# Centred weights for the node norms, shared bodies between the hops, and other tables of steps, in a fused four-layer graph network on one Trainium2 core

## The chip, the cores and the metric

The kernel is one program on one of the cores of a Trainium2 chip. TensorE (PE in the profile), VectorE (DVE), ScalarE (ACT), GpSimd (POOL) and SyncE (SP) each run an instruction stream of their own and wait for each other by semaphores. The metric is the device time of one execution in microseconds (us). All data is 32-bit floating point, but for indices.

## The reference, cut to what matters

There are 100000 nodes with 128 features and 25000 edges, sorted by destination. Four graph layers follow each other, and after each the result is added to the layer's input and normalised over the features:

```python
def _layernorm(x, axis=-1, eps=1e-05):
    m = jnp.mean(x, axis=axis, keepdims=True)
    v = jnp.var(x, axis=axis, keepdims=True)
    return (x - m) / jnp.sqrt(v + eps)
...
    x = _layernorm(x + _L0_gnn_ref(x, src, dst, edge_weight, ...))   # three graph convolutions, each with a batch norm
    x = _layernorm(x + _L1_gnn_ref(x, ...))   # x @ w_self.T + b_self + mean over edges of (x @ w_neigh.T)[src]
    x = _layernorm(x + _L2_gnn_ref(x, ...))   # four graph convolutions, three with gelu, the last with a layer norm
    x = _layernorm(x + _L3_gnn_ref(x, ...))   # two SAGE layers, 128 -> 256 -> 128, relu between
```

A node that no edge ends at gets nothing from its neighbours. For such nodes the first layer adds one constant row to x, the second `x @ w_self.T + b_self`, the third one constant row, and the fourth two matrix products with a relu between. Nearly all nodes pass through four layer norms without a gather.

## The kernel before, in words

The kernel treats edges and nodes apart. A **hop** is one gather over edges with the work on the gathered rows: 25 units of 8 tiles of 128 edges. The **node pipeline** computes all 100000 rows as if no edge ended there: 98 units of 1024 rows. At the end the stage `edge_nodes` computes the rows at which an edge does end and writes them over.

In order of time there are a setup, three hops with batch norm statistics (h0 to h2), then the **chain** of seven hops h3 to h9 with the node pipeline beside it (1420 to 4531 us in the profile), then `edge_nodes`. The seven hops: h3 (norm, product, bias), h4 (norm, own product, gelu), h5 and h6 (weight, product, gelu), h7 (weight, product with centred weights, a norm with affine), h8 (norm with an add), h9 (SAGE product, bias).

A hop is a list of steps, and each step belongs to one engine: `gather` on POOL issues 8 indirect DMAs (L905), `weigh` on ACT scales the gathered tiles (L1055), `turn` and `product` on PE transpose and multiply (L853, L859), `total` on DVE sums over edges of one destination by a scan (L1230), `biased` and `affine` are DVE's (L1255, L1271, L1274), `shift` is a POOL addition at h7's end (L926), `gelu` is ACT's (L1134), `store` and `load` are SP's DMAs. The node pipeline has steps of the same kind: `add0` on POOL adds the first constant row (L1399), `dst_gather` on POOL fetches rows for `edge_nodes` (L1425), `root` on ACT takes the square root of four variances at once (L1574), `scale` on DVE takes the reciprocal (L1594) and forms the bias n_nm of the norm from mean and reciprocal (L1596), `apply3` and `apply4` on ACT apply scale and bias tile by tile (L1320), `copy3` copies the turned rows out of PSUM (L1540), `hidden0`, `hidden1` and `second` are the SAGE layers on PE (L1482, L1489, L1493) in one PSUM bank pair, `relu0` and `relu1` on ACT stand between them (L1561), `sum1`, `sum2`, `sum3` and `stats1` on DVE add and take statistics (L1606 to L1637, L794).

Time is cut into **bodies**. In each body every step of the hop is done for one edge unit, and in every second body each step of the node pipeline for one node unit. The order of instructions on an engine is written by hand: a table PLAN gives for each step of a hop how many bodies it lags (the first number) and its position within the body (the second), and NODE_ORDER gives positions of the node steps beside each hop. `run` (L103) writes out the bodies, four to a period, and turns the steady part into a loop, except on POOL, where all is written out. `segments` (L1668) makes one block for a list of hops: each engine runs the bodies of one hop, then those of the next. On POOL and SP a wait for the last store of the previous hop stands at each boundary. Two blocks make up the chain, h3 to h5 and h6 to h9, and all engines meet between them. The hops take 31, 31, 29, 29, 29, 29 and 28 bodies, 206 in all.

`paired(nm, ...)` in the following functions addresses n_nm; `hold` counts a semaphore up ahead of each DMA; `stored` waits for a hop's stores.

Of the kernel before, what the change touches and what calls it, by code (L numbers as in the profile page):

```python
# [71 lines left out]
def first(i):  # L72
    return isinstance(i, int) and i == 0
# [29 lines left out]
def run(eng, n_bodies, steps, unrolled=False):  # L103
# [48 lines left out]
    for b in range(best[1] * PERIOD, n_bodies):  # L152
# [14 lines left out]
        "gather": (1, 1.64), "root_h": (1, 1.98), "scale_h": (1, 4.83), "biased": (4, 7.09), "turn": (1, 9.7),  # L167
        "load": (0, 10.41), "new_x": (1, 11.13), "product": (3, 12.73), "store_x": (1, 13.68), "store": (4, 15.85),
        "before_norm": (0, 17.35), "total": (1, 19.2),
    },  # L170
    ("ln_self", "gelu"): {
        "load": (0, 0.01), "root_h": (1, 0.98), "self_turn": (0, 2.33), "turn": (3, 4.6), "gelu": (4, 4.7),
        "scale_h": (1, 5.47), "store": (4, 5.47), "self_copy": (0, 6.23), "total": (3, 8.4), "new_x": (1, 8.83),
        "before_norm": (0, 9.52), "self_product": (0, 12.1), "scale_x": (2, 17.12), "product": (3, 18.13),
        "biased": (3, 18.21), "store_x": (1, 18.24), "gather": (0, 18.36),
    },
# [8 lines left out]
    ("ln_add", "scale"): {  # L185
        "scale_h": (1, 2.83), "total": (2, 4.12), "gather": (0, 5.02), "root_h": (1, 5.19), "out_rows": (3, 6.02),
        "turn": (2, 6.32), "new_x": (1, 7.44), "product": (2, 13.87), "load": (0, 14.59), "store": (3, 15.8),
        "before_norm": (0, 17.92), "store_x": (1, 18.1),
    },
    ("sage", "bias"): {  # L190
        "sage_relu": (1, 2.36), "hidden": (1, 3.36), "product": (2, 8.26), "message": (1, 9.67), "biased": (2, 10.11),
        "total": (1, 13.41), "sage_turn": (0, 13.76), "gather": (1, 14.04), "load": (0, 15.1),
        "sage_copy": (0, 19.14), "store": (2, 19.68),
    },
    "nodes": {
# [18 lines left out]
        "product0": 0.87, "store": 1.09, "apply3": 1.21, "copy3": 1.33, "stats1": 3.81, "load": 4.2, "sum2": 5.09,  # L214
        "sum3": 5.31, "turn3": 6.29, "turn0": 6.53, "hidden0": 7.8, "hidden1": 7.95, "relu0": 8.45, "add0": 9.47,
        "second": 10.61, "root": 13.61, "scale": 14.45, "dst_gather": 14.79, "copy0": 15.26, "sum1": 16.28,
        "dst_store": 17.45, "relu1": 18.12, "apply4": 19.99,
    },
    ("ln_self", "gelu"): {
# [4 lines left out]
    },  # L224
    ("weight", "gelu"): {
# [4 lines left out]
    },  # L230
    ("weight", "affine"): {
# [4 lines left out]
    },  # L236
    ("ln_add", "scale"): {
# [14 lines left out]
def gnn_stack(nc, A, out):  # L252
# [59 lines left out]
    with ExitStack() as ctx:  # L312
# [1355 lines left out]
        def segments(segs, more=False):  # L1668
# [22 lines left out]
            with nc.Block() as block:  # L1691
# [219 lines left out]
```

## Time and profile before

| | us |
|---|---|
| runs, not profiled | 5122.57, 5126.48, 5126.98 (median 5126.48) |
| profiled execution | 5114.93 |
| its span | 5113.1 |

| engine | busy us | share of the span |
|---|---|---|
| PE | 3507.5 | 69% |
| DVE | 3669.7 | 72% |
| ACT | 2657.7 | 52% |
| POOL | 3054.7 | 60% |

No engine is near its limit over the whole span, so the shares say little by themselves. The stages have different limits, and each has to be read by its own window. A way to measure the pace of a stage is the start time of an instruction that stands once in each node unit, such as POOL's L1399: the difference between its first and last start in a window, divided by the number of steps between, is the period of one node unit and of two edge units. By the windows of the program's stages the hops of the chain run from about 1420 (h3), 1861 (h4), 2326 (h5), 2716 (h6), 3088 (h7), 3579 (h8) and 3979 (h9) to 4531 us.

### The profile page before, as it was taken

The page shows a single profiled execution, that of the slowest core. Times are in us where ns is not written, and L with a number is a line of the kernel's source. Part 1 is how long each engine was busy: PE and PEld are TensorE (multiplying, and loading weights), DVE is VectorE, ACT ScalarE, POOL GpSimd, SP SyncE. Part 2 cuts the span into 40 slices and gives each one's busy share as a digit, 9 for nine tenths or more (in the row PEclk, how much of TensorE's full clock was granted, in tenths as well). Part 3 has the DMA queues.
Part 4 walks back from the last instruction along what each step waited for, and adds up shares of the span by engine and source line. Part 5 has one row for each costly group of instructions (what it writes and reads, how often), then busy time and mean ns, then how long its engine had stood idle before and what let it go on. Part 6 is the DMA issues. An engine that isn't in the chain of part 4 may idle for free. (4 is left out here: it accounts for less than half of the span.)

```text
span 5113.1 us, 65771 instructions
## 1 busy us (share of the span) xinstructions
PE 3507.5 (69%) x18160; PEld 2604.2 (51%) x18160; DVE 3669.7 (72%) x6762; ACT 2657.7 (52%) x5630; POOL 3054.7 (60%) x2734
## 2 busy tenths in 40 slices
PE   0884444434437778787877887666787999958876
PEld 0332443333435556665665665555566566536654
DVE  7885545545579979987776877898888455458884
ACT  0001545545525558876776875444777444425554
POOL 0763757767676636636756766665775444416665
PEclk9997666656568789998888898777888999979988
DMA  3321323433344535543333432222555333235552
GB/s 121 106 92 32 103 91 118 128 100 125 121 147 168 168 118 172 184 138 109 123 119 98 134 125 79 93 93 89 182 192 171 102 106 105 93 109 182 181 170 77
DMA packets 238513, 634.43 MB, mean 124 GB/s; under 512 B 60749, under 2 KB 91306, under 8 KB 237409
## 3 DMA queue, kind: packets, MB, share of 16 engines
q1 hardware_dynamic: 152920, 477.53, 26.3%
q0 software_dynamic: 81536, 152.95, 11.1%
q10 hardware_dynamic: 3856, 1.64, 0.1%
q8 instruction: 81, 1.33, 0.1%
q14 instruction: 120, 0.98, 0.1%
HBM read 374.85 MB, written 258.59 MB: 124 GB/s over the span
## 5 line engine op out<-in xcount | busy, mean ns | idle before, releaser
L905 POOL DMA_INDIRECT raw<-tab_z,slot_idx x588 | 684.6, 1164 | 284.9 <-issue 172.6
L794 DVE BATCH_NORM_STATS2 n_st<-n_u 128x6 f32<-128x256 f32 x1960 | 694.8, 418 | 29.3 <-POOL n_u L1399 8.9
L905 POOL DMA_INDIRECT raw<-tab_g,slot_idx x588 | 586.7, 998 | 197.8 <-issue 171.3
L859 PE MATMUL wide<-w_L_gnn_W,agg 128*128 128x128 f32 x2352 | 439.9, 364 | 263.8 <-DVE agg L1230 256.6
L859 PEld LDWEIGHTS wide<-w_L_gnn_W,agg 128*128 128x128 f32 x2352 | 418.4, 274 | 306.5 <-DVE agg L1230 262.2
L1399 POOL TENSOR_TENSOR n_u<-n_xin,c_row 128x1024 f32<-128x1024 f32 x98 | 230.7, 2354 | 548.0 <-PE wide L853 545.3
L1320 ACT ACTIVATE n_x<-n_u,n_nm,n_rs 128x128 f32<-128x128 f32 x980 | 390.0, 480 | 191.6 <-DVE n_nm L1596 180.8
L1230 DVE TENSOR_TENSOR_SCAN agg<-same,agg,wide 128x1024 f32<-128x1024 f32 (+1 forms) x192 | 440.0, 2292 | 67.6 <-PE wide L1041 50.2
L1493 PEld LDWEIGHTS wide<-ws,n_hT 128*128 128x128 f32 x3136 | 442.8, 229 | 79.1 <-issue 79.1
L1482 PE MATMUL wide<-n_x3T,ws 128*128 128x512 f32 x784 | 410.0, 656 | 89.8 <-ACT n_x3T L1540 86.8
L1493 PE MATMUL wide<-ws,n_hT 128*128 128x128 f32 x3136 | 461.4, 317 | 0.0
L905 POOL DMA_INDIRECT raw<-tab_a,slot_idx x392 | 378.3, 965 | 138.0 <-issue 113.7
L1561 ACT ACTIVATE n_hT<-wide,b_col 128x512 f32<-128x512 f32 x392 | 267.8, 686 | 274.7 <-PE wide L1482 270.6
L853 PE MATMUL wide<-ident,raw 128*128 128x128 f32 x784 | 148.5, 351 | 375.1 <-DMA raw<-tab_z,slot_idx 357.8
L1320 ACT ACTIVATE n_out<-n_u,n_nm,n_rs 128x128 f32<-128x128 f32 x980 | 389.1, 482 | 12.0 <-DVE n_nm L1596 6.0
L1606 DVE TENSOR_TENSOR n_u<-wide,n_x 128x1024 f32<-128x1024 f32 x98 | 120.0, 1224 | 297.3 <-PE wide L1493 287.2
L853 PEld LDWEIGHTS wide<-ident,raw 128*128 128x128 f32 x784 | 120.2, 182 | 393.2 <-issue 247.5
L853 PE MATMUL wide<-ident,n_x 128*128 128x128 f32 x980 | 157.2, 313 | 221.2 <-ACT n_x L1320 127.8
L1568 ACT ACTIVATE n_xT<-wide 128x1024 f32<-128x1024 f32 (+1 forms) x123 | 124.8, 1014 | 334.5 <-PE wide L853 322.1
L698 PE MATMUL wide<-low,hot 128*128 128x512 bf16 x1176 | 272.4, 381 | 36.1 <-DVE low L651 36.1
L1482 PEld LDWEIGHTS wide<-n_x3T,ws 128*128 128x128 f32 x784 | 142.9, 204 | 292.7 <-ACT n_hT L1561 116.1
L859 PE MATMUL wide<-wsC,n_xT 128*128 128x128 f32 x1960 | 273.6, 299 | 19.8 <-ACT n_xT L1568 19.8
(241 smaller groups left out, 8384.7 us busy)
## 6 DMA issues: line engine op xcount, KB each, us to landing
xinh<-xs_x SPq DMA_DIRECT2D x120, 512.0 KB, 5.0
n_xin<-in_x_dram SPq DMA_DIRECT2D x98, 512.0 KB
out_dram<-n_out SPq DMA_DIRECT2D x98, 512.0 KB
tab_z<-outr SPq DMA_DIRECT2D x72, 512.0 KB
xs_x<-xnew SPq DMA_DIRECT2D x72, 512.0 KB, 3.0
tab_a<-outr SPq DMA_DIRECT2D x72, 512.0 KB, 2.7
tab_g<-outr SPq DMA_DIRECT2D x72, 512.0 KB, 2.7
xinh<-tab_a SPq DMA_DIRECT2D x48, 512.0 KB, 3.9
```

Of the source, the lines that this page charges most:

```text
L698: last = pe.matmul(bank[2 * n + h][:, :], hot[l][:, n, h * P:(h + 1) * P], low[l][:, min(n, 1), :], start=False, stop=False, skip_group_ch ...
L794: return dve.bn_stats(st[:, pair, :], src[:, j:j + 2, :].rearrange("p t f -> p f t"))
L853: last = pe.transpose(dst[:, j * P:(j + 1) * P], src[:, j, :], ident[:, :])
L859: last = pe.matmul(dst[:, j * P:(j + 1) * P], lhs[:, j, :], rhs, start=True, stop=True)
L905: pool.indirect_dma_start(out=raw[p][:, j, :], out_offset=None, in_=self.table, in_offset=bass.IndirectOffsetOnAxis(ap=column(self.idx, u. ...
L1230: dve.tensor_tensor_scan(flat(agg[p], nt), same[:, bass.ds(u.no * UE, nt * P)], src, start, ALU.mult, ALU.add).then_inc(Q("summed"), 1)
L1320: last = act.activation(dst[:, j, :], src[:, j, :], ACT.Identity, bias=n_nm[p][:, at:at + 1], scale=n_rs[p][:, at:at + 1])
L1399: pool.tensor_tensor(n_u0[:, :, :], n_xin[:, :, :], over(c3_row), ALU.add).then_inc(Q("u0_ready"), 1)
L1482: pe.matmul(psB0[:, c * GE:(c + 1) * GE], ws1[:, c * P:(c + 1) * P], flat(n_x3T)[:, h * GE:(h + 1) * GE], start=True, stop=True).then_inc( ...
L1493: last = pe.matmul(psB0[:, j * P:(j + 1) * P], n_hT[c][:, j, :], ws2[:, c, :], start=False, stop=(c == 1), skip_group_check=True)
L1561: act.activation(flat(n_hT[c])[:, h * GE:(h + 1) * GE], psB0[:, c * GE:(c + 1) * GE], ACT.Relu, bias=b1_col[:, c:c + 1]).then_inc(Q("hT_re ...
L1568: act.activation(flat(n_xT, nt), psA[:, 0:nt * P], ACT.Copy).then_inc(Q("xT_ready"), 1)
```

## The change

The change has three parts.

First, weights and biases of the node pipeline are centred in the setup: from each row of the product matrices wsC and ws2, of the biases and of the constant row of the third layer the mean over the features is taken off. The result of each layer's addition then has mean zero, so the norm needs only its scale. On DVE `scale` ends with the reciprocal, n_nm is left out, and on ACT `apply` becomes a copy with a scale. `edge_nodes` keeps the old form.

Second, all seven hops stand in one block, and the last body of a hop is also the first body of the next: positions of the old hop are halved into 0 to 10, those of the new one into 10 to 20. The gather (POOL) and load (SP) of a hop's first unit wait there for the previous hop's stores. Node steps in such a body have a table of their own, HAND_ORDER. The hops take 28, 30, 30, 30, 28, 29 and 38 bodies, with six shared 207 in all.

Third, all tables for the chain have other numbers.

```diff
     ("weight", "gelu"): {
-        "biased": (2, 2.33), "turn": (1, 3.48), "gelu": (2, 5.03), "total": (1, 10.54), "weigh": (0, 13.17),
-        "gather": (0, 15.67), "store": (1, 16.77), "product": (1, 17.46),
+        "gelu": (4, 2.51), "store": (5, 6.11), "biased": (3, 7.75), "total": (2, 9.76), "gather": (1, 9.8),
+        "weigh": (2, 10.08), "product": (3, 12.81), "turn": (2, 17.18),
     },
     ("weight", "affine"): {
-        "biased": (2, 3.39), "gather": (0, 4.62), "shift": (2, 6.28), "weigh": (1, 6.95), "root_p": (2, 7.07),
-        "store": (2, 8.37), "turn": (1, 8.99), "total": (1, 14.26), "affine": (2, 16.81), "product": (1, 17.23),
+        "weigh": (1, 0.45), "root_p": (2, 0.63), "shift": (3, 1.93), "turn": (1, 2.17), "total": (1, 3.28),
+        "affine": (2, 4.37), "store": (2, 11.08), "product": (1, 13.06), "gather": (0, 14.44), "biased": (1, 18.05),
...
-                    dve.tensor_tensor(wsC[:, :], wsI[:, :], bank[5][:, 0:P], ALU.subtract)
+                    dve.tensor_tensor(wsC[:, :], wsI[:, :], bank[5][:, 0:P], ALU.subtract).then_inc(S("wsC_left"), 1)
+                    dve.wait_ge(S("wsC_left"), 1)
+                    rows_of = (wsC[:, :], row["L1_gnn_b_self"][:, :], row["L3_gnn_b2"][:, :], ws2[:, 0, :], ws2[:, 1, :])
+                    for k, x in enumerate(rows_of):
+                        last = dve.tensor_reduce(node_mean[:, k:k + 1], x, mybir.AxisListType.X, ALU.add)
+                    last.then_inc(S("node_sums"), 1)
+                    dve.wait_ge(S("node_sums"), 1)
+                    dve.tensor_scalar(node_mean[:, 0:5], node_mean[:, 0:5], 1.0 / P, None, ALU.mult
+                                      ).then_inc(S("node_sums"), 1)
+                    dve.wait_ge(S("node_sums"), 2)
+                    to = (wsC[:, :], bsC[:, :], b2C[:, :], ws2[:, 0, :], ws2[:, 1, :])
+                    for k, x in enumerate(rows_of):
+                        dve.tensor_scalar(to[k], x, node_mean[:, k:k + 1], None, ALU.subtract)
...
             def gather(self, pool, u):
                 Q, p = self.Q, u.parity
                 need(pool, Q(self.raw_read), u.done - 2)
-                hold(pool, Q)
+                if first(u.no) and self.after is not None:
+                    self.after.stored(pool)
+                hold(pool, S)
...
             def load(self, sp, u):
                 Q, p, nt = self.Q, u.parity, tiles_in(u)
+                if first(u.no) and self.after is not None:
+                    self.after.stored(sp)
...
-                    last = act.activation(dst[:, j, :], src[:, j, :], ACT.Identity, bias=n_nm[p][:, at:at + 1],
-                                          scale=n_rs[p][:, at:at + 1])
+                    if self.edges:
+                        last = act.activation(dst[:, j, :], src[:, j, :], ACT.Identity, bias=n_nm[p][:, at:at + 1],
+                                              scale=n_rs[p][:, at:at + 1])
+                    else:
+                        last = act.activation(dst[:, j, :], src[:, j, :], ACT.Copy, scale=n_rs[p][:, at:at + 1])
...
+                    if not self.edges:
+                        dve.reciprocal(rs[:, :], n_sd[:, :]).then_inc(Q("scales"), 1)
+                        return
                     dve.reciprocal(rs[:, :], n_sd[:, :]).then_inc(Q("nodes_rs"), 1)
...
-                                      xinh[1][:, 0:nt, :] if self.edges else over(a2_row, nt), ALU.add
+                                      xinh[1][:, 0:nt, :] if self.edges else over(a2C, nt), ALU.add
...
-                                      xinh[0][:, 0:nt, :] if self.edges else over(row["L1_gnn_b_self"], nt), ALU.add
+                                      xinh[0][:, 0:nt, :] if self.edges else over(bsC, nt), ALU.add
...
+            def stretches():
+
+                start = 0
+                for n, seg in enumerate(segs):
+                    hop, hand = seg["hop"], n + 1 < len(segs)
+                    bodies = seg["bodies"] - hand - (n > 0)
+                    yield seg, start + (n > 0), bodies, [(hop, start, 1, 0)], seg["order"]
+                    start += seg["bodies"] - hand
+                    if hand:
+                        segs[n + 1]["hop"].after = hop
+                        before = start - seg["bodies"] + 1
+                        yield (None, start, 1, [(hop, before, 0.5, 0), (segs[n + 1]["hop"], start, 0.5, 10)],
+                               seg["hand_order"])
...
-                    for n, seg in enumerate(segs):
-                        if n and segs[n - 1]["hop"] is not None:
-                            segs[n - 1]["hop"].stored(pool)
-                        steps = streams(seg, lambda x: x.pool_steps(pool))
+                    for part in plan:
+                        steps = streams(part, lambda x: x.pool_steps(pool))
...
-        segments(parts[0:3], more=True)
-        segments(parts[3:7])
+        segments([segment(hop, nodes=nodes, bodies=length, order=NODE_ORDER[hop.front, hop.post],
+                          hand_order=HAND_ORDER[hop.front, hop.post]) for hop, length in zip(chain, lengths)])
```

What the tables make of the order is seen at three places. The line numbers of the changed kernel are some 60 higher. First DVE in h7, in the body in which the node pipeline's `scale` stands; np_rs is the reciprocal of the hop's own norm, sq its rows, n_st the statistics of the node norms. Before:

```order
L1230 SCALAR_TENSOR_TENSOR agg<-same,agg,wide 128x1024
L830 RECIPROCAL np_rs<-np_sd 128x8
L1271 TENSOR_TENSOR sq<-sq,np_rs 128x1024
L1274 TENSOR_TENSOR sq<-sq,r_L_gnn_gamma 128x1024
L94 REGISTER_ALU
L1594 RECIPROCAL n_rs<-n_sd 128x32
L1596 SCALAR_TENSOR_TENSOR n_nm<-n_st,n_rs 128x32
```

And in the changed kernel:

```order
L1290 SCALAR_TENSOR_TENSOR agg<-same,agg,wide 128x1024
L1672 TENSOR_TENSOR n_u<-wide,n_x 128x1024
L850 BN_STATS n_st<-n_u 128x6 x4
L886 RECIPROCAL np_rs<-np_sd 128x8
L1331 TENSOR_TENSOR sq<-sq,np_rs 128x1024
L1334 TENSOR_TENSOR sq<-sq,r_L_gnn_gamma 128x1024
L94 REGISTER_ALU x2
L1658 RECIPROCAL n_rs<-n_sd 128x32
L1315 ISA
L1315 SCALAR_TENSOR_TENSOR sq<-wide,nd_c,b4C 128x128
```

The third sum of the node pipeline (L1672, before at L1606) has come between the scan and the affine, n_nm is gone, and the reciprocal is followed by the bias step of the next edge unit.

Second ACT in a node unit of h5; n_x is `apply3`, n_x3T `copy3`, n_hT the relus, n_out `apply4`, outr the gelu and scaled the weighing. Before:

```order
L1320 ACTIVATE n_x<-n_u,n_nm,n_rs 128x128 x8
L1134 ACT_TABLE_LOAD
L1134 ACTIVATE outr<-sq 128x1024
L1540 ACTIVATE n_x3T<-wide 128x1024
L1561 ACTIVATE n_hT<-wide,b_col 128x512 x4
L1320 ACTIVATE n_out<-n_u,n_nm,n_rs 128x128 x8
```

And in the changed kernel, in the last unit of the hop, where the loop is left and the weighing has only four tiles:

```order
L1384 ACTIVATE n_x<-n_u,n_rs 128x128 x8
L1603 ACTIVATE n_x3T<-wide 128x1024
L1194 ACT_TABLE_LOAD
L1194 ACTIVATE outr<-sq 128x1024
L1624 ACTIVATE n_hT<-wide,b_col 128x512 x2
L1115 ACTIVATE scaled<-raw,nsrc_c 128x128 x4
L1624 ACTIVATE n_hT<-wide,b_col 128x512 x2
L1384 ACTIVATE n_out<-n_u,n_rs 128x128 x8
```

The gelu with its table load has moved from ahead of `copy3` to behind it, and one weighing now stands between the first and the second pair of relus.

Third POOL where h5 ends (table g1) and h6 begins (table g2). Before:

```order
L905 DMA raw_0<-tab_g1,slot_idx 128x128 x4
L1399 TENSOR_TENSOR n_u0<-n_xin,c3_row 128x1024
L1425 DMA xdst_0<-in_x_dram,dst_idx 128x128 x2
L1399 TENSOR_TENSOR n_u0<-n_xin,c3_row 128x1024
L1425 DMA xdst_1<-in_x_dram,dst_idx 128x128 x2
L1691 UNCONDITIONAL_BRANCH
L38 ISA x8
L1692 UNCONDITIONAL_BRANCH
L905 DMA raw_0<-tab_g2,slot_idx 128x128 x8
```

And in the changed kernel:

```order
L963 DMA raw_0<-tab_g1,slot_idx 128x128 x4
L1462 TENSOR_TENSOR n_u0<-n_xin,c3_row 128x1024
L1488 DMA xdst_0<-in_x_dram,dst_idx 128x128 x2
L1462 TENSOR_TENSOR n_u0<-n_xin,c3_row 128x1024
L1488 DMA xdst_1<-in_x_dram,dst_idx 128x128 x2
L963 DMA raw_0<-tab_g2,slot_idx 128x128 x8
```

The barrier (L38 and the branches around it) is gone; the first gather of h6 stands at the same place behind the second node unit's rows.

## Rows read from the trace of the kernel before

**Rows 1.** Windows: stretch, length; busy (instructions) PE, PEld, DVE, ACT, POOL; clock, DMA, GB/s.

```profile
1500.00:1700.00 200.00, 137.25 (x726) 108.20 (x727) 193.65 (x366) 106.45 (x246) 137.49 (x125) 0.81 0.50 169
1900.00:2200.00 300.00, 242.19 (x1668) 198.82 (x1667) 280.58 (x674) 256.64 (x473) 194.47 (x187) 0.98 0.52 175
2430.00:2640.00 210.00, 169.25 (x958) 129.74 (x958) 160.87 (x318) 157.43 (x333) 156.24 (x148) 0.87 0.38 124
...
3240.00:3500.00 260.00, 171.81 (x856) 141.39 (x856) 232.98 (x381) 112.21 (x280) 175.24 (x147) 0.77 0.28 92
3630.00:3900.00 270.00, 216.38 (x1207) 170.70 (x1205) 233.15 (x381) 213.67 (x563) 197.12 (x186) 0.87 0.59 196
4030.00:4370.00 340.00, 332.47 (x1511) 208.54 (x1510) 174.52 (x336) 155.24 (x250) 167.91 (x155) 0.98 0.32 104
```

**Rows 2.** Line L1399 in h5, h6, h7, h8: count, ns, first and last start.

```profile
L1399 POOL TENSOR_TENSOR n_u<-n_xin,c_row x7: 2346/2348/2353, 2451.7 to 2615.4; 128x1024 f32<-128x1024 f32 x7
...
L1399 POOL TENSOR_TENSOR n_u<-n_xin,c_row x8: 2348/2356/2367, 2803.0 to 2983.1; 128x1024 f32<-128x1024 f32 x8
...
L1399 POOL TENSOR_TENSOR n_u<-n_xin,c_row x7: 2337/2339/2344, 3256.5 to 3481.8; 128x1024 f32<-128x1024 f32 x7
...
L1399 POOL TENSOR_TENSOR n_u<-n_xin,c_row x9: 2362/2366/2378, 3654.3 to 3876.4; 128x1024 f32<-128x1024 f32 x9
```

**Rows 3.** Windows of line L1596 alone: h3 to h6, h7, h8; DVE busy (count).

```profile
1420.00:3088.00 1668.00, 14.40 (x58) 0.87 0.42 138
3088.00:3579.00 491.00, 49.21 (x15) 0.79 0.28 91
3579.00:3979.00 400.00, 23.48 (x15) 0.87 0.53 178
```

**Rows 4.** Timeline in h7, DVE and POOL: start, us, engine, line, operation.

```profile
3366.31 5.24 DVE L1596 SCALAR_TENSOR_TENSOR n_nm<-n_st,n_rs 128x32 f32<-128x32 f32 x1
...
3366.85 2.34 POOL L926 TENSOR_TENSOR outr<-sq,r_L_gnn_beta 128x1024 f32<-128x1024 f32 x1
3369.15 2.34 POOL L1399 TENSOR_TENSOR n_u<-n_xin,c_row 128x1024 f32<-128x1024 f32 x1
```

**Rows 5.** POOL's lines in h6, h7, h8: count, busy, mean ns, idle before.

```profile
L905 POOL DMA_INDIRECT raw<-tab_g,slot_idx x125 | 122.0, 976 | 38.1 <-issue 36.6 <-ACT scaled L1055 1.2 <-DMA n_xin<-in_x_dram 0.3
...
L1425 POOL DMA_INDIRECT xdst<-in_x_dram,dst_idx x16 | 15.3, 953 | 3.6 <-issue 3.1
...
L905 POOL DMA_INDIRECT raw<-tab_g,slot_idx x112 | 114.0, 1017 | 33.1 <-issue 33.1
L926 POOL TENSOR_TENSOR outr<-sq,r_L_gnn_beta 128x1024 f32<-128x1024 f32 x14 | 32.9, 2351 | 47.4 <-DVE sq L1274 47.3
...
L905 POOL DMA_INDIRECT raw<-tab_a,slot_idx x157 | 150.2, 957 | 68.3 <-issue 45.1 <-DVE uh L1157 23.1
L1425 POOL DMA_INDIRECT xdst<-in_x_dram,dst_idx x20 | 27.3, 1363 | 4.6 <-issue 4.6
```

**Rows 6.** Timeline of POOL where h6 begins.

```profile
2716.53 0.94 POOL L905 DMA_INDIRECT raw<-tab_g,slot_idx  x1 [20.83 <-POOLq L39]
```

**Rows 7.** Timeline of ACT in h5, from one node unit.

```profile
2508.76 2.43 ACT L1055 ACTIVATE scaled<-raw,nsrc_c 128x128 f32<-128x128 f32 x8
2511.10 3.17 ACT L1320 ACTIVATE n_x<-n_u,n_nm,n_rs 128x128 f32<-128x128 f32 x8
2516.36 1.28 ACT L1134 ACT_TABLE_LOAD   x1 [2.09 <-DVE sq L1255]
2517.65 1.06 ACT L1134 ACTIVATE outr<-sq 128x1024 f32<-128x1024 f32 x1
...
2522.71 0.69 ACT L1561 ACTIVATE n_hT<-wide,b_col 128x512 f32<-128x512 f32 x1 [1.02 <-PE wide L1482]
```

**Rows 8.** Timeline of DVE in the setup.

```profile
21.34 0.28 DVE L479 TENSOR_REDUCE row_mean<-w_L_gnn_W 128x1 f32<-128x128 f32 x1
```

**Rows 9.** POOL's lines in h3.

```profile
L905 POOL DMA_INDIRECT raw<-tab_z,slot_idx x107 | 113.3, 1059 | 32.6 <-issue 31.7 <-DMA n_xin<-in_x_dram 0.9
```

More of the change, by code:

```diff
@@ L170 @@
+        "new_x": (1, 16.73), "total": (2, 16.89), "store": (3, 18.35),
     },
     ("ln_self", "gelu"): {
[L172 to L175, printed above, removed]
+        "store_x": (4, 0.85), "biased": (5, 1.42), "scale_h": (2, 1.77), "turn": (4, 3.38), "root_h": (2, 3.48),
@@ L176 @@
+        "self_turn": (1, 3.92), "store": (5, 9.1), "gelu": (5, 9.16), "total": (4, 9.4), "self_copy": (1, 9.75),
+        "new_x": (2, 11.7), "self_product": (1, 11.76), "gather": (1, 11.82), "scale_x": (3, 13.82),
+        "before_norm": (1, 16.82), "load": (0, 17.15), "product": (4, 17.54),
     },
     ("weight", "gelu"): {
-        "biased": (2, 2.33), "turn": (1, 3.48), "gelu": (2, 5.03), "total": (1, 10.54), "weigh": (0, 13.17),
-        "gather": (0, 15.67), "store": (1, 16.77), "product": (1, 17.46),
+        "gelu": (4, 2.51), "store": (5, 6.11), "biased": (3, 7.75), "total": (2, 9.76), "gather": (1, 9.8),
@@ L194 @@
+        "sage_copy": (0, 18.52),
     },
     "nodes": {
[5 rows of a table removed]
[4 rows of a table added]
+        "copy0": (3, 17.93), "second": (8, 19.2), "root": (1, 19.33),
     },
@@ L881, in __init__ @@
                 self.table, self.idx, self.x_from, self.x_to = table, idx, x_from, x_to
-                self.col, self.bias, self.none = col, bias, none
+                self.col, self.bias, self.none, self.after = col, bias, none, None
                 self.Q = S.named(name)
@@ L1703, in _ @@
+                    if nodes is not None and nodes.edges:
+                        pool.wait_ge(nodes.Q("put_out"), 16 * NT)
                 @block.sync
                 def _(sp):
-                    for n, seg in enumerate(segs):
-                        hop = seg["hop"]
-                        if n and segs[n - 1]["hop"] is not None:
-                            segs[n - 1]["hop"].stored(sp)
-                        if hop is not None and hop.none is not None:
-                            sp.dma_start(hop.dest[NONE_ROW:NONE_ROW + P, :], hop.none).then_inc(hop.Q("none_out"), 16)
-                        steps = streams(seg, lambda x: x.sp_steps(sp))
-                        run(sp, seg["bodies"], steps)
-                        if hop is not None and hop is segs[-1]["hop"]:
-                            hop.stored(sp)
@@ L1715, in _ @@
-                    for seg in segs:
-                        if seg["nodes"] is not None and not seg["nodes"].edges and not more:
-                            sp.wait_ge(seg["nodes"].Q("out_out"), 16 * NUN)
-                            for p in range(2):
-                                sp.wait_ge(seg["nodes"].Q("dst_out", p), 16 * ((NUN + 1 - p) // 2))
-                            break
+                    for part in plan:
+                        new = part[3][-1][0]
+                        if new is not None and new.none is not None and (part[0] is None or part[1] == 0):
+                            sp.dma_start(new.dest[NONE_ROW:NONE_ROW + P, :], new.none).then_inc(new.Q("none_out"), 16)
+                        run(sp, part[2], streams(part, lambda x: x.sp_steps(sp)))
@@ L1722, in _ @@
+                    if last_hop is not None:
+                        last_hop.stored(sp)
+                    if nodes is not None and not nodes.edges and not more:
+                        sp.wait_ge(nodes.Q("out_out"), 16 * NUN)
+                        for p in range(2):
+                            sp.wait_ge(nodes.Q("dst_out", p), 16 * ((NUN + 1 - p) // 2))
                 @block.tensor
                 def _(pe):
-                    for seg in segs:
-                        hop = seg["hop"]
-                        stats = hop is not None and hop.post == "stats"
-                        run(pe, seg["bodies"], streams(seg, lambda x: x.pe_steps(pe)))
-                        if stats:
-                            pe.wait_ge(hop.Q("sums"), NU)
-                            for ps, x in ((psB0, z_sum), (psB1, sq_sum)):
-                                for j in range(UT):
-                                    last = pe.matmul(ps[:, 0:1], x[:, j, :], ones_col[:, :],
-                                                     start=(j == 0), stop=(j == UT - 1))
-                            last.then_inc(hop.Q("stats_done"), 1)
+                    for part in plan:
+                        run(pe, part[2], streams(part, lambda x: x.pe_steps(pe)))
@@ L1736, in _ @@
+                    if last_hop is not None and last_hop.post == "stats":
+                        pe.wait_ge(last_hop.Q("sums"), NU)
+                        for ps, x in ((psB0, z_sum), (psB1, sq_sum)):
+                            for j in range(UT):
+                                last = pe.matmul(ps[:, 0:1], x[:, j, :], ones_col[:, :],
+                                                 start=(j == 0), stop=(j == UT - 1))
+                        last.then_inc(last_hop.Q("stats_done"), 1)
                 @block.scalar
@@ L1751, in segments, with segment @@
+                    for part in plan:
+                        run(dve, part[2], streams(part, lambda x: x.dve_steps(dve)))
+                    if last_hop is not None and last_hop.post == "stats":
+                        bn_finish(dve, last_hop.Q)
             S.close()
-        def segment(hop=None, nodes=None, origin=0, bodies=None, order=None):
+        def segment(hop=None, nodes=None, origin=0, bodies=None, order=None, hand_order=None):
             bodies = bodies or NU + max(at[0] for at in hop.plan.values())
-            return {"hop": hop, "nodes": nodes, "origin": origin, "bodies": bodies, "order": order}
+            return {"hop": hop, "nodes": nodes, "origin": origin, "bodies": bodies, "order": order,
+                    "hand_order": hand_order}
```

137 lines of the change are left out of this document (77 added, 60 removed), and 69 rows, old and new, of tables (HAND_ORDER, NODE_ORDER, PLAN).

## The prediction

> **What bounds the kernel now.** I read the page first for the shape (no engine above 72% busy over the span, so no one engine bounds the whole), then windows in the steady middle of each hop of the chain, then the start times of POOL's add of one node unit, then what POOL does in one unit, then the seams between hops. A node unit takes two bodies, and a hop has 25 edge units at one a body, so a change of one microsecond in a hop's period per node unit is worth 12.5 us.
>
> The windows [rows 1] show different limits. In h3 DVE is busy 193.65 of 200 us, in h4 280.58 of 300: both DVE-bound. In h9 PE is busy 332.47 of 340: PE-bound. In h7 and h8 DVE is busy 232.98 of 260 and 233.15 of 270: near its limit, not at it. The periods come from the first and last start of the add and its count [rows 2]: h5 (2615.4 - 2451.7)/6 = 27.3 us, h6 180.1/7 = 25.7, h7 225.3/6 = 37.55, h8 222.1/8 = 27.8.
>
> What makes h7 long is one tiny instruction, n_nm (L1596), which forms the bias of the norm from mean and scale. Through h3 to h6 it takes 14.40/58 = 0.25 us; in h7 the 15 take 49.21 us and in h8 23.48 [rows 3]. The timeline shows why [rows 4]: n_nm starts at 3366.31 and ends at 3371.55; POOL runs the hop's add (L926) from 3366.85 and the node add (L1399) from 3369.15 to 3371.49. It ends when the second add does. DVE stands still for both, with everything queued behind it.
>
> POOL's own floor for a unit, gathers counted with the issue time ahead of them [rows 5]: in h6 (122.0 + 38.1)/125 = 1.28 us a gather, 16 of them 20.5; the node add 2.36 [rows 2]; two dst gathers (15.3 + 3.6)/8 = 2.4: 25.3, so h6 stands within half a microsecond of its floor already. In h8 (150.2 + 45.1)/157 x 16 = 19.9, plus 2.4, plus (27.3 + 4.6)/10 = 3.2: 25.5. In h7 (114.0 + 33.1)/112 x 16 = 21.0, two hop adds at 2.35, one node add 2.34, two dst gathers 2.4: 30.4, and its hop add waits 47.4 us for DVE. Between h5 and h6 POOL waits 20.83 us for the barrier [rows 6].
>
> **The change part by part**, against the profiled execution's 5114.93 us.
>
> n_nm goes in the node pipeline. In h7 I take its whole 49.21 us [rows 3]: DVE is on the path there (90% busy), the work behind n_nm moves up, and POOL has 37.55 - 30.4 = 7 us of slack a unit. -49. Bounds: 0, if the block passes to another DVE instruction, and (37.55 - 30.4) x 12.5 = -89, where the earlier affine also removes POOL's wait and the hop falls to its floor. In h8 the 23.48 us would give 1.9 a unit, but POOL's floor of 25.5 stands close, so I take 26.0: 1.8 x 12.5 = -22 (bounds 0 and -28). In h3 and h4 each unit loses 0.25 us of a full DVE: -3 each. In h9 PE covers it: 0.
>
> ACT's apply turns from a form with bias, 3.17 us for eight tiles, to a copy with scale, for which the nearest row is the hop's own scaled copy, 2.43 [rows 7]. Two of these a unit make 1.5 us. In h5 PE, DVE, ACT and POOL are busy 169, 161, 157 and 156 of 210 us [rows 1], none at its limit: a loop of waits through ACT (root with its table load, apply, gelu with its table load, the copies between matmuls) sets it. The new order spreads that loop over more bodies (gelu two bodies later, product two later, store four later), and the copy shortens it. So h5 should fall close to POOL's floor; I take 25.6, 1.7 x 12.5 = -21, and 25.4 for h6, -4. Bounds: 0 and -30 for both on the good side, and on the other side the second rival.
>
> The seams. Before, a hop's first gather stands behind the previous hop's last body, and between h5 and h6 a barrier stops every engine; after, the first gather and load stand in that last body and wait there themselves. What is queued behind the waiting gather on POOL is the node add and the dst gathers, and behind the load on SP the node's loads and stores, and the chain of node units waits for these; before, they waited at the same place behind the boundary's wait, so this is a shift of the wait, not a new one. The stall of 20.83 goes, of which I count some 12, as the first h6 unit starts that much closer to a normal unit. Against it stand one more body in all (207 for 206, half a unit, 12.8) and 32 bodies without a hop's gather instead of 31. Deeper plans leave 13 of those at the very end of h9. I take 0, with bounds of -30 (the stall and one like half of it elsewhere) and +50 (the body, and six seams with 6 us each, an estimate).
>
> Setup gains 14 short DVE instructions (five sums, a scale and five subtractions on weights and biases, three more on the row a2) at 0.28 [rows 8]: +4, before the first block ends, with no cover.
>
> Sum: -49 - 22 - 3 - 3 - 21 - 4 + 0 + 4 = -98, so 5017 on the profiled execution. The median of the runs, 5126.48, lies 11.6 above it; taken from the median: 5028.
>
> **A rule weighed against the trace.** The row shows a DVE instruction of 0.25 us taking 5.24 while POOL adds run [rows 4]. The Trainium skill, "SBUF — State Buffer", section "SBUF: two separate sides", says that the port pair which DVE and GpSimd share is an exclusive lock, that a DVE instruction with two SBUF inputs and a GpSimd instruction that reads SBUF exclude one another for their whole length; by that rule, the trace agrees. The rule speaks against the change too: the lock doesn't go with n_nm, since both POOL adds stay, and by it the first rival would come out.
>
> **Rivals.**
>
> A, the block passes on. Both POOL adds remain, still one behind the other in every second body of h7, and DVE has other instructions with two inputs from SBUF (the affine's two, the multiplications and additions of the two sums). If one of them now falls under the adds, h7 keeps its 37.55: -49 goes, 5077. For it: the pair of adds costs 4.7 us in one stretch. Against it: behind the affine now stand the reciprocal and the eight bias steps, which read PSUM, as in the row behind the blocked one.
>
> B, the slower side. In h5 and h6 the new ACT order puts the gelu with its table load (1.28 + 1.06) and the weighing (2.43) between the copy of the turned rows and the second pair of relus [rows 7], that is inside the loop in which PE's first layer waits for the second to release its PSUM bank. If that loop is what set 27.3, it becomes 27.3 + 4.8 less the 1.0 which a relu waits for PE now = 31.1. Then h5 costs +47 and h6 (31.1 - 25.7) x 12.5 = +68 in place of -21 and -4: -98 + 25 + 115 = +42, 5168. It decides from a period of 29.4 in both hops, where 25 x 29.4 equals 662.5 + 73. Against it: those waits of relus for PE would absorb part, and my sum of the loop's other terms is 23 to 24 us, below POOL's floor.
>
> C, gathers slow down. In h3, where DVE is 97% busy, a gather takes (113.3 + 32.6)/107 = 1.36 us [rows 9], in h6 1.28: 1.3 us a unit. If h5, h6 and h8 go that way, +1.3 x 37.5 = +49: 5077. Against it: h8 at 86% of DVE has 1.24.
>
> D, it does more: h7 and h8 at POOL's floor (-89, -28) and the seams at -30: -174, 4952.
>
> E, it doesn't do what it says: the copy with scale costs what the form with bias does. That leaves at most 0.74 x 25 = 18 in h5 and h6, 5046, within the forecast's own range.
>
> **How the numbers follow.** Forecast 5028 with its own range of 4985 to 5075 (h7 up to its floor or half its gain, seams to either side), E included: 0.60. D 0.10, A 0.10, C 0.07, B 0.08; A and C together cancel the sum, no change: 0.05. What a measurement of this kernel can tell from no change is about 0.2%, 10 us. Faster 0.60 + 0.10 + 0.10 + 0.07 = 0.87, same 0.05, slower 0.08. The range reaches from D's 4945 to 5110 beyond A and C.
>
> **What would show it.** The node add's period: h7 about 33.6, h8 26, h5 25.6, h6 25.4, h3, h4 and h9 unchanged; DVE idle in h7 where n_nm stood, and no two-input DVE instruction above 1.3 us there (else A); the apply at 2.4 us for eight (else E); no POOL wait near 20 us between hops. Wrong, if h5 or h6 stand above 27 (B), if gathers exceed 1.3 (C), or if the seams together lose more than 50.

## The result, and the profile after

The changed kernel takes 4958.86 us (median; 4952.51 to 4972.78) against 5124.52 us for the kernel before on the same chip: a ratio of 0.9681, 95% interval 0.9659 to 0.9703. It is faster by 3.2%. The time lies within the stated range (4945 to 5110), but below the forecast's own (4985 to 5075), and near rival D's 4952, which had a chance of 0.10. The profiled executions differ by as much: 5114.93 before, 4952.51 after. The working below is in these two.

First the windows in the steady middle of the hops of the changed kernel (h3 to h9 in this order; columns as in [rows 1]):

```profile
1560.00:1780.00 220.00, 162.80 (x844) 128.30 (x843) 207.05 (x385) 108.43 (x272) 134.24 (x127) 0.80 0.50 166
1960.00:2180.00 220.00, 183.60 (x1224) 154.19 (x1222) 208.91 (x497) 180.50 (x346) 140.81 (x134) 0.94 0.56 180
2347.00:2560.00 213.00, 183.07 (x1092) 141.68 (x1091) 177.63 (x351) 163.76 (x376) 168.00 (x161) 0.89 0.43 138
2687.00:2900.00 213.00, 179.32 (x1098) 138.31 (x1096) 180.00 (x354) 165.29 (x380) 167.84 (x161) 0.92 0.43 138
3030.00:3330.00 300.00, 226.29 (x1216) 181.52 (x1216) 293.90 (x527) 149.00 (x401) 244.19 (x208) 0.82 0.33 110
3405.00:3640.00 235.00, 187.71 (x1151) 145.16 (x1149) 210.23 (x349) 187.66 (x530) 187.02 (x171) 0.95 0.64 214
3740.00:4200.00 460.00, 450.07 (x2044) 279.65 (x2043) 226.98 (x432) 194.80 (x338) 214.41 (x208) 0.99 0.32 104
```

In h7 DVE has gone from 233 of 260 us [rows 1] to 293.9 of 300: it is full. In h9 PE is as full as before. The starts of the node addition, now line L1462, answer to [rows 2] (h5, h6, h7, h8):

```profile
L1462 POOL TENSOR_TENSOR n_u<-n_xin,c_row x9: 2355/2363/2380, 2347.1 to 2548.9; 128x1024 f32<-128x1024 f32 x9
...
L1462 POOL TENSOR_TENSOR n_u<-n_xin,c_row x9: 2350/2369/2386, 2685.5 to 2888.4; 128x1024 f32<-128x1024 f32 x9
...
L1462 POOL TENSOR_TENSOR n_u<-n_xin,c_row x9: 2352/2358/2372, 3057.1 to 3301.4; 128x1024 f32<-128x1024 f32 x9
...
L1462 POOL TENSOR_TENSOR n_u<-n_xin,c_row x9: 2351/2370/2647, 3405.9 to 3615.0; 128x1024 f32<-128x1024 f32 x9
```

Divided by eight steps these are 25.2, 25.4, 30.5 and 26.1 us a node unit, against 27.3, 25.7, 37.55 and 27.8. h7 stands at the floor worked out for POOL, 30.4.

But the periods don't account for all of it. A gather's line, read hop by hop, gives the first and the last start of a hop's 196 gathers. Of h4 and then h5, before:

```profile
L905 POOL DMA_INDIRECT raw<-tab_a,slot_idx x196: 940/944/1780, 1861.8 to 2230.8; - x196
...
L905 POOL DMA_INDIRECT raw<-tab_g,slot_idx x196: 940/944/2011, 2326.5 to 2651.5; - x196
```

and after:

```profile
L963 POOL DMA_INDIRECT raw<-tab_a,slot_idx x196: 940/944/1872, 1843.4 to 2217.7; - x196
...
L963 POOL DMA_INDIRECT raw<-tab_g,slot_idx x196: 940/944/2014, 2269.0 to 2582.6; - x196
```

The seam, from the last gather of h4 to the first of h5, is 96 us before and 51 after. The whole chain cut in this way, with the end of a hop's last gather as the border, in us of the profiled executions:

| stretch | before | after | difference | forecast |
|---|---|---|---|---|
| up to h3's first gather (setup, h0 to h2) | 1418.2 | 1419.8 | +1.6 | +4 |
| h3's gathers | 366.0 | 369.8 | +3.8 | -3 |
| h4's | 370.0 | 375.3 | +5.3 | -3 |
| h5's | 325.9 | 314.5 | -11.4 | -21 |
| h6's | 312.1 | 315.6 | +3.5 | -4 |
| h7's | 439.1 | 371.7 | -67.4 | -49 |
| h8's | 335.7 | 318.6 | -17.1 | -22 |
| h9's | 485.0 | 492.1 | +7.1 | 0 |
| six seams between hops | 412.5 | 239.8 | -172.7 | 0 with the tail |
| tail behind h9's gathers | 68.0 | 152.8 | +84.8 | |
| edge_nodes | 580.6 | 580.7 | 0 | 0 |
| sum (span) | 5113.1 | 4950.7 | -162.4 | -98 |

The border between a hop and its seam is soft by some microseconds, and so is each single line: in a second profiled execution of the changed kernel (`after_again`, 4964.01 us) the gathers of h3 to h9 take 363.9, 371.3, 314.8, 316.2, 380.2, 322.2 and 495.9 us, so a difference of up to 8 us in one hop can't be told from this spread. Within the gathers the gain is 76 us (69 by the second execution), where the forecast had 102; at the seams and in the tail it is 88 (84), where it had none.

### The profile page after: what moved, and what is told of

It reads as the page before. It is cut to its first block and busy times, and to the rows that moved or that the text cites. A ratio compares the mean times of both kernels' runs of the same rounds, so it can differ in the third digit from the quotient of the medians.

```text
span 4950.7 us, 65888 instructions
## 1 busy us (share of the span) xinstructions
PE 3471.8 (70%) x18160; PEld 2559.8 (52%) x18160; DVE 3604.9 (73%) x6675; ACT 2516.1 (51%) x5632; POOL 3034.8 (61%) x2734
## 5 line engine op out<-in xcount | busy, mean ns | idle before, releaser
L1462 POOL TENSOR_TENSOR n_u<-n_xin,c_row 128x1024 f32<-128x1024 f32 x98 | 232.4, 2371 | 501.6 <-PE wide L909 401.5
L915 PE MATMUL wide<-w_L_gnn_W,agg 128*128 128x128 f32 x2352 | 403.0, 342 | 160.7 <-DVE agg L1290 153.7
L915 PEld LDWEIGHTS wide<-w_L_gnn_W,agg 128*128 128x128 f32 x2352 | 388.6, 256 | 205.2 <-DVE agg L1290 153.9
L1545 PE MATMUL wide<-n_x3T,ws 128*128 128x512 f32 x784 | 430.4, 681 | 63.2 <-ACT n_x3T L1603 43.7
L963 POOL DMA_INDIRECT raw<-tab_a,slot_idx x392 | 394.1, 1005 | 115.6 <-issue 113.3
L1290 DVE TENSOR_TENSOR_SCAN agg<-same,agg,wide 128x1024 f32<-128x1024 f32 (+1 forms) x192 | 440.7, 2295 | 30.4 <-PE wide L1101 17.7
L1672 DVE TENSOR_TENSOR n_u<-wide,n_x 128x1024 f32<-128x1024 f32 x98 | 119.2, 1217 | 258.6 <-PE wide L1556 258.6
L915 PE MATMUL wide<-wsC,n_xT 128*128 128x128 f32 x1960 | 268.5, 296 | 34.3 <-ACT n_xT L1631 34.3
L974 POOL DMA_INDIRECT got<-node_tab,src_idx x196 | 192.2, 980 | 155.3 <-POOLq L39 94.2
L915 PEld LDWEIGHTS wide<-wsC,n_xT 128*128 128x128 f32 x1960 | 258.1, 211 | 52.5 <-ACT n_xT L1631 40.9
```

What stands on the lines that cost most here:

```text
L915: last = pe.matmul(dst[:, j * P:(j + 1) * P], lhs[:, j, :], rhs, start=True, stop=True)
L963: pool.indirect_dma_start(out=raw[p][:, j, :], out_offset=None, in_=self.table, in_offset=bass.IndirectOffsetOnAxis(ap=column(self.idx, u. ...
L974: pool.indirect_dma_start(out=got8[u.parity][:, j, :], out_offset=None, in_=node_tab, in_offset=bass.IndirectOffsetOnAxis(ap=column(src_id ...
L1290: dve.tensor_tensor_scan(flat(agg[p], nt), same[:, bass.ds(u.no * UE, nt * P)], src, start, ALU.mult, ALU.add).then_inc(Q("summed"), 1)
L1462: pool.tensor_tensor(n_u0[:, :, :], n_xin[:, :, :], over(c3_row), ALU.add).then_inc(Q("u0_ready"), 1)
L1545: pe.matmul(psB0[:, c * GE:(c + 1) * GE], ws1[:, c * P:(c + 1) * P], flat(n_x3T)[:, h * GE:(h + 1) * GE], start=True, stop=True).then_inc( ...
```

## The experiments

Sums over the profiled execution of each run, cut as in the table, serve for all that follows:

| run | median us | ratio to before, 95% interval | gathers | seams | tail | h7's period |
|---|---|---|---|---|---|---|
| before | | | 2634 | 413 | 68 | 36.6 |
| only_centre | 5082.16 | 0.9930 (0.9913 to 0.9946) | 2600 | 406 | 67 | 34.2 |
| only_tables | 5081.77 | 0.9927 (0.9910 to 0.9944) | 2631 | 378 | 68 | 35.3 |
| no_centre (tables and shared bodies) | 5098.34 | 0.9955 (0.9939 to 0.9971) | 2655 | 279 | 163 | 35.9 |
| no_hand (centring and tables) | 4968.66 | 0.9706 (0.9686 to 0.9726) | 2556 | 346 | 66 | 30.7 |
| changed kernel | 4958.86 | 0.9681 (0.9659 to 0.9703) | 2558 | 240 | 153 | 30.5 |

The periods here are taken over a longer part of each hop than in [rows 2], so before's h7 reads 36.6. The old tables with shared bodies weren't tried.

**Parts of the change, one or two at a time.** `no_centre` puts the bias form of the node norm back into the changed kernel:

```diff
-                    if not self.edges:
-                        dve.reciprocal(rs[:, :], n_sd[:, :]).then_inc(Q("scales"), 1)
-                        return
...
-                    else:
-                        last = act.activation(dst[:, j, :], src[:, j, :], ACT.Copy, scale=n_rs[p][:, at:at + 1])
```

> The changed kernel with n_nm computed and used again in the node pipeline (the norm has its bias form); weights stay centred, new tables and shared bodies stay. Theory N (the stall of n_nm under POOL's adds was the cost): the adds are still there, n_nm takes 3 to 5 us a unit again in h7, h7's period goes from 30.55 to about 35, h8 from 26 to 27.5: 4959 + 56 + 19 + 5 = about 5040. Theory O (the new order was the gain: POOL's add in h7 no longer waits for the affine of its own body, and n_nm no longer falls under the adds): n_nm takes about 0.25 us, h7 stands near 31: about 4970.

Measured 5098.34: the totals of both theories fall, though h7's period, 35.9, is near theory N's 35. Tables and shared bodies without the centring are worth 0.4%, not most of it.

`only_centre` has the centring with the old PLAN, NODE_ORDER and two blocks.

> The kernel before with only the centring: no n_nm in the node pipeline and the copy with scale; old tables, two blocks, no shared bodies. Theory N: h7 from 37.5 to 32.5 or less (the stall of 5.0 gone), h8 from 27.9 to 26, h5 down by up to 1: 5124 - 62 - 24 - 10 = about 5030. Theory O: POOL's add still waits for the affine in h7, and the block passes to another DVE instruction: h7 37, total about 5105.

Measured 5082.16, between the two. h7's lines on DVE and POOL in this run, from 310 us:

```profile
L1684 DVE TENSOR_TENSOR n_u<-n_u,n_rs 128x1024 f32<-128x1024 f32 x9 | 14.6, 1626 | 0.0
L1672 DVE TENSOR_TENSOR n_u<-wide,n_x 128x1024 f32<-128x1024 f32 x9 | 11.0, 1225 | 36.9 <-PE wide L1556 36.9
...
L984 POOL TENSOR_TENSOR outr<-sq,r_L_gnn_beta 128x1024 f32<-128x1024 f32 x18 | 42.4, 2355 | 33.4 <-DVE sq L1334 33.3
```

The stall is gone from DVE but for 0.4 us in L1684, and the time comes back as waits: the third sum waits 4.1 us a unit for PE's second layer, and POOL's add 3.7 for the affine.

`only_tables` has the new PLAN and NODE_ORDER alone, `no_centre` without shared bodies.

> The changed kernel's tables alone: n_nm and the bias form are back, the hops stand in two blocks with a boundary's wait between hops as before. Theory N: h5 and h6 gain (25.3), h7 stays at 35 to 37: about 5070. Theory O: h7 near 31, h5 and h6 near 25.3: about 5000.

Measured 5081.77, nearer to theory N. Here n_nm is still held up, for 1.6 us on average over its 0.2, and DVE waits for PE and POOL for DVE (h7, 350 us):

```profile
L1290 DVE TENSOR_TENSOR_SCAN agg<-same,agg,wide 128x1024 f32<-128x1024 f32 (+1 forms) x17 | 39.8, 2338 | 34.3 <-PE wide L909 34.3
L1656 DVE SCALAR_TENSOR_TENSOR n_nm<-n_st,n_rs 128x32 f32<-128x32 f32 x11 | 20.0, 1822 | 0.4
...
L984 POOL TENSOR_TENSOR outr<-sq,r_L_gnn_beta 128x1024 f32<-128x1024 f32 x17 | 40.1, 2360 | 43.0 <-DVE sq L1334 42.8
```

`no_hand` has centring and tables, and two blocks with a boundary's wait between hops as before:

```diff
-        segments([segment(hop, nodes=nodes, bodies=length, order=NODE_ORDER[hop.front, hop.post],
-                          hand_order=HAND_ORDER[hop.front, hop.post]) for hop, length in zip(chain, lengths)])
...
+        segments(parts[0:3], more=True)
+        segments(parts[3:7])
```

> The changed kernel without the shared bodies: two blocks as before, each hop's bodies begin behind the last body of the one before. As forecast (seams cost nothing on balance): 4959. If the seams are what the forecast missed: 12 for the barrier between h5 and h6 and some 3 to 6 at each of five other seams, about 4990 to 5000. The periods inside the hops are the changed kernel's in both cases.

Measured 4968.66. Centring alone gives 36 us, tables alone 36, both together 149: the two parts need each other. The rows of h7 say how. In the changed kernel (300 us):

```profile
L1703 DVE TENSOR_TENSOR n_u<-n_u,bsC 128x1024 f32<-128x1024 f32 x10 | 28.5, 2850 | 0.3
...
L1672 DVE TENSOR_TENSOR n_u<-wide,n_x 128x1024 f32<-128x1024 f32 x10 | 12.0, 1200 | 0.0
...
L984 POOL TENSOR_TENSOR outr<-sq,r_L_gnn_beta 128x1024 f32<-128x1024 f32 x20 | 47.5, 2377 | 4.4 <-DVE sq L1334 4.2
```

With both, neither engine waits for the other to speak of (in `no_hand` itself the same two waits are 8.1 and 10.4 of 270 us). The block has in fact passed on, to the addition of the second layer's bias (L1703, 2.85 us for 1.23). This is the sign that rival A named, but its consequence, a period that stays at 37.55, didn't come: the block costs DVE 1.6 us a unit and keeps it full, and POOL is full at the same period, with 244.2 us busy and 50.5 of issue in 300.

**One number of the tables.** `centre_shift3` adds to `only_centre` the later POOL add of h7:

```diff
-        "biased": (2, 3.39), "gather": (0, 4.62), "shift": (2, 6.28), "weigh": (1, 6.95), "root_p": (2, 7.07),
-        "store": (2, 8.37), "turn": (1, 8.99), "total": (1, 14.26), "affine": (2, 16.81), "product": (1, 17.23),
+        "biased": (2, 3.39), "gather": (0, 4.62), "shift": (3, 1.93), "weigh": (1, 6.95), "root_p": (2, 7.07),
+        "store": (3, 8.37), "turn": (1, 8.99), "total": (1, 14.26), "affine": (2, 16.81), "product": (1, 17.23),
```

> The kernel before with the centring, and of all the new tables two numbers: in h7 POOL's add (shift) and its store one body later, so that the add is for the unit whose affine ran in the body before. In the run with the centring alone h7's period was 34.2, with POOL waiting 3.7 us a unit for the affine and DVE 4.1 for PE's second layer. Theory lag (POOL's wait for the affine holds the period up): the wait falls below 1 us, h7 goes to 31, total 5082 - 3.2 x 12.5 = about 5042. Theory loop (the wait of the third sum for PE's second layer holds it): POOL waits somewhere else, h7 stays near 34, total about 5080.

Measured 5062.00 (0.9885, 0.9859 to 0.9911): half of the 40 us that the theory of the lag said. h7's period is 33.0, and both waits have shrunk but remain (300 us):

```profile
L1672 DVE TENSOR_TENSOR n_u<-wide,n_x 128x1024 f32<-128x1024 f32 x9 | 11.0, 1225 | 28.6 <-PE wide L1556 28.6
...
L984 POOL TENSOR_TENSOR outr<-sq,r_L_gnn_beta 128x1024 f32<-128x1024 f32 x18 | 42.4, 2357 | 20.2 <-DVE sq L1334 20.0
```

So the lag is one entry of those that matter in h7; which others stand for the remaining 2.5 us a unit wasn't tried.

**What in the centring counts.** `nnm_unused` computes n_nm in the changed kernel, and ACT doesn't use it; `identity_zero` leaves n_nm out, and gives ACT's form with bias a column of zeros:

```diff
                     else:
-                        last = act.activation(dst[:, j, :], src[:, j, :], ACT.Copy, scale=n_rs[p][:, at:at + 1])
+                        last = act.activation(dst[:, j, :], src[:, j, :], ACT.Identity, bias=zero_f[:, 0:1],
+                                              scale=n_rs[p][:, at:at + 1])
```

> The changed kernel with n_nm computed on DVE again, but not used: ACT keeps its copy with scale (and waits for n_nm by its place). Splits the 139 us between the run without centring (5098) and the changed kernel (4959). Theory DVE (the stall of n_nm under POOL's adds costs): n_nm takes some 2 us a unit in h7, h7's period 34 to 36, total 5050 to 5095. Theory ACT (the form with bias, 3.17 for 2.43 us, lies on the loops): h7 near 31, total about 4970.

> The changed kernel without n_nm, but with ACT's apply in the form with bias again (the bias is a column of zeros). The other half of the 139 us. Theory ACT: h7 34 to 36, h5 and h6 25.7, total 5050 to 5095. Theory DVE: 0 to 18 us over the changed kernel, as the rival E of the prediction priced it: 4959 to 4977, h7 near 30.6.

Measured 5030.18 (0.9821, 0.9797 to 0.9844) and 5009.88 (0.9789, 0.9768 to 0.9810): 71 and 51 us over the changed kernel, of 139 for both. Each theory named one of them, and both have a share. Within the hops n_nm costs most in h7: its gathers take 41 us more than in the changed kernel, of 56 in all gathers, and the period is 34.3. The block and the wait of POOL's add for the affine are back there (310 us):

```profile
L1659 DVE SCALAR_TENSOR_TENSOR n_nm<-n_st,n_rs 128x32 f32<-128x32 f32 x9 | 19.7, 2186 | 0.3
...
L984 POOL TENSOR_TENSOR outr<-sq,r_L_gnn_beta 128x1024 f32<-128x1024 f32 x18 | 42.5, 2360 | 30.7 <-DVE sq L1334 30.6
```

The form on ACT costs 15 us in the gathers, most of it in h7 (12), 17 at the seams and 10 in the tail. Seams and tail hold 32 bodies without a gather, that is 16 node units, and take 419 us in `identity_zero` against 393 in the changed kernel (397 in its second execution): 1.4 to 1.7 us a node unit, near the 1.5 by which two applies are longer. So where the node pipeline runs alone, ACT's apply is on its path. n_nm costs as much there (423 us in `nnm_unused`), though its own time there is 9 us; where the rest comes from isn't shown. The rows of `identity_zero` in h7, against 390 and 387 ns in the changed kernel:

```profile
L1384 ACT ACTIVATE n_x<-n_u,zero_f,n_rs 128x128 f32<-128x128 f32 x80 | 31.8, 480 | 0.0
L1384 ACT ACTIVATE n_out<-n_u,zero_f,n_rs 128x128 f32<-128x128 f32 x80 | 31.7, 482 | 0.0
```

`nnm_one_input` puts another instruction in n_nm's place:

```diff
+                    if not self.edges:
+                        dve.tensor_scalar(paired(nm, 4 * UT), moment(n_st, 1, 4 * UT), -1.0, None, ALU.mult
+                                          ).then_inc(Q("scales"), 1)
+                        return
```

> As the run with n_nm computed but unused, but the instruction in its place is a multiplication of the means by -1: the same output and place, one input from SBUF in place of two. Theory of the two inputs (an instruction with two SBUF inputs can't run beside POOL's additions): it takes 0.2 to 0.35 us, h7 stays near 30.8 and the total is 4965 to 4975. Rival (whatever stands in that place waits for POOL, or the added instruction as such costs): it takes about 2 us like n_nm in that run, h7 about 34.3, total about 5030.

Measured 5031.92 (0.9826, 0.9811 to 0.9841), as with n_nm itself. The theory of the two inputs fell. The instruction's line, in h4 to h6 and then in h7 (least, middle and greatest ns):

```profile
L1660 DVE TENSOR_SCALAR n_nm<-n_st x37: 180/181/2269, 1908.7 to 2883.7; 128x32 f32<-128x32 f32 x37
...
L1660 DVE TENSOR_SCALAR n_nm<-n_st x9: 2173/2175/2182, 3094.7 to 3367.3; 128x32 f32<-128x32 f32 x9
```

Free it takes 0.18 us, in h7 2.18 every time, with one input. The rival's first form, that whatever stands there is held up, doesn't hold either: the reciprocal right ahead of it, also with one input from SBUF, overlaps the same addition and isn't held up (3.1 us for nine), nor are the bias steps that stand in this place in the changed kernel (L1315, 343 ns).

**The seams.** The changed kernel and `no_hand` were run again on one chip, in five rounds each.

> The changed kernel again, for the comparison with the next run on the same chip: 4959.

> The changed kernel without the shared bodies again, beside the run before it. By the first run the shared bodies are worth about 10 us, inside the uncertainty of that comparison: 4969. If the prediction's zero for the seams holds, no difference to the run before; if the bound of 30 holds, 4989.

Measured 4962.13 (0.9685, 0.9671 to 0.9698) and 4962.40 (0.9697, 0.9684 to 0.9711). The shared bodies make no difference that can be measured. The table above shows what they do: they take 107 us from the seams and give 87 to the tail (101 and 90 in this second pair), where the node units that would have run at the seams now run alone, 13 bodies at 11.8 us. What shortens the seams on balance is the other two parts: with 28 bodies without a gather in either kernel, 413 us before and 346 in `no_hand`, 14.7 and 12.4 a body; with the tables alone 378, with the centring alone 406. Here too the parts need each other: with the new tables and shared bodies, the centring is worth 49 us at the seams and in the tail (442 in `no_centre`, 393 after), with the old tables 7. Which of the tables' entries count there stays open.

**A better version.** After the change h5, h6 and h8 stand near POOL's floor. `dve_add0` does the node pipeline's first addition on DVE in these hops:

```diff
+                def add0_dve(u):
+                    need(dve, Q("u0_turned"), u.done - 1)
+                    need(dve, Q("n1_stats"), u.done - 1)
+                    dve.wait_ge(Q("x_in"), u.done * 16)
+                    dve.tensor_tensor(n_u0[:, :, :], n_xin[:, :, :], over(c3_row), ALU.add
+                                      ).then_inc(Q("u0_ready"), 1)
```

with positions just ahead of `stats1`.

> The changed kernel with the node pipeline's first addition on DVE in place of POOL in the bodies of h5, h6 and h8 (not in the shared ones). If POOL's stream is what bounds these hops (25.2, 25.3 and 26.1 us a unit), they fall by up to 2.36 and then meet DVE, which is busy 20.9 a unit and gets 1.22 more: h5 and h6 about 23.3, h8 about 24.8: 4959 - 2 x 12.5 x 1.9 - 12.5 x 1.3 = about 4895. Rival: the wait of the statistics for this addition (2.5 us a unit in h5) shows that a loop through DVE and PE sets the period; then 4950 to 4960.

Measured 4928.03 (0.9631, 0.9609 to 0.9653): the lowest median of all runs, but 31 us below the changed kernel where 64 were expected. The rival, a loop through DVE and PE, is out: h5 falls to 23.4 us a unit, h6 to 24.2, h8 to 24.5. The gathers of these hops gain 50 us, and the seams lose 18 of them again; why isn't shown. DVE is busy 185.4 of 200 us in h5:

```profile
2340.00:2540.00 200.00, 176.04 (x1090) 137.09 (x1089) 185.40 (x355) 162.85 (x375) 150.64 (x153) 0.92 0.45 147
```

`dve_add0_h7` does the same in h7 too:

> As the run with the node pipeline's first addition on DVE in h5, h6 and h8 (4928), and in h7 too. There DVE was busy 293.9 of 300 us with 1.6 us a unit of block by POOL, and POOL full. Theory DVE-bound: 1.22 more for DVE, less of the block as only POOL's hop addition is left; h7 between 29.5 and 31, total 4920 to 4935. Rival: POOL's floor set h7 and falls by 2.36, the block vanishes: h7 28.6, total about 4904.

Measured 4939.16 (0.9631, 0.9615 to 0.9648): no difference to `dve_add0`. L1714, the addition that was held up, is back at 1225 ns, but POOL's add waits for the affine again, and the period is 31.7 (300 us):

```profile
L1714 DVE TENSOR_TENSOR n_u<-n_u,bsC 128x1024 f32<-128x1024 f32 x10 | 12.2, 1225 | 0.3
...
L988 POOL TENSOR_TENSOR outr<-sq,r_L_gnn_beta 128x1024 f32<-128x1024 f32 x19 | 47.3, 2490 | 31.1 <-DVE sq L1338 30.9
```

The rival is out: without the block h7 doesn't fall to POOL's lower floor. It doesn't meet the other theory's 29.5 to 31 either, and DVE is busy 278.1 of 300 us, less than before the move; what sets 31.7 stays open.

## Why the prediction was right or wrong

Right in direction and range, and the largest gain within a hop is where it was forecast. The sum gave -98, and -162 was measured; that this is near D's -174 is in part luck, as the seams and the tail gave 88 where D had 30, and h7 and h8 84 where D had 117. The terms one by one:

- n_nm in h7, forecast at -49, measured -67 (-59 in the second execution). The cause holds: put back, the instruction costs 71 us in all, and h7's gathers take 41 more than in the changed kernel. The size was wrong, and so was the working behind it. It took the stall as if DVE's path alone set the period. `only_centre` shows that the stall's end alone gives 28 us in h7's gathers (439 to 411), since POOL's add and DVE's third sum then wait elsewhere; the tables, which the sum gave nothing in h7, make up the rest by moving these waits out of the way.
- The copy on ACT. The sum gave it a part in h5, and rival E priced its loss at 18 at most. It is 51. The two durations [rows 7] held. The price was taken from two hops, h5 and h6, and the longer form costs most in h7, at the seams and in the tail.
- h5 and h6, forecast at -21 and -4: -11 and +4 in the gathers, although the periods came out as forecast (25.2 and 25.4). The rule of 12.5 periods a hop failed here, as the first and last units don't run at the period: over all its gathers h5 took 26.6 us a unit (325.9/12.25) where its middle took 27.3, and takes 25.7 where its middle takes 25.2.
- h8, -22 forecast and -17 measured; its gathers went from 1.24 us [rows 5] to (147.9 + 42.6)/144 = 1.32, a slowdown as rival C had it, in this hop alone (h5 and h6: 1.27). What slows them isn't shown:

```profile
L963 POOL DMA_INDIRECT raw<-tab_a,slot_idx x144 | 147.9, 1027 | 42.6 <-issue 42.1 <-DMA n_xin<-in_x_dram 0.3
```

- h3 and h4, -3 each, came out at +4 and +5, and at -2 and +1 in the second execution: 3 us can't be told here.
- The seams, forecast at 0 with bounds of -30 and +50, came out at -88 with the tail. This is the step that failed. Its working counted the barrier's stall and one more body at 12.8 us, half of h6's period, and so took it that the bodies without a gather cost the same before and after. They took 15.5 us each before ((412.5 + 68.0)/31), and 12.3 after ((239.7 + 152.8)/32): the tables and the centring made them cheaper, as `no_hand` shows. The shared bodies, on which the working dwelt, are indeed worth nothing on balance. Nor is the barrier: `no_hand` keeps it, with a wait of 24.5 us on POOL between h5 and h6, and takes the same time.
- The setup cost 2, of 4 forecast; the first gather of h3 starts between 1418.0 and 1425.8 us in the runs with the same setup, so neither can be told.
- Rival B didn't come: h5 and h6 stand at 25.2 and 25.4, far from 29.4. Of A the block came, and not its price. D's total came near, by other terms: not the seams' stall but the cheaper bodies.

## What to carry to other kernels

A stall that stands out in the trace is worth less than its length when the engines around it wait for each other in a loop (28 of 49 us here, with the old order): end it, and see which wait takes its place; the order that goes with it can be worth as much again. Cut the whole span into stretches before the sum is made, and price those without steady state (seams and tail) by their own rows. Moving work to an engine with room pays in a hop in which one engine alone is full (`dve_add0`, 31 us); where two are full and lock each other out, the move ended the lock here and gained nothing (`dve_add0_h7`).

## What the runs showed of the hardware

An instruction of VectorE with a single input was held up by GpSimd's additions as one with two was: 0.18 us free and 2.18 in h7 (`nnm_one_input`). In the same run, the reciprocals (0.34 us), the statistics (0.42 us) and the bias steps, which read PSUM (0.34 us), went on beside the additions and took the same time as without them. The Trainium skill, "SBUF — State Buffer", section "SBUF: two separate sides", names two kinds of DVE instruction that take the shared pair, those with two SBUF inputs and those in a mode with two ports; the first kind alone, on which the expectation rested, doesn't explain this run, and whether the multiplication ran in such a mode no run here shows.
